# Layer norm coefficients of later input chunks on GpSimd, and the first sequence of the first attention group carried alone behind the last scan

## What was changed

The coefficients of input chunks 2 and 3 move from VectorE to GpSimd, which made those of chunk 1 before; GpSimd's constants move to the start of its queue; ScalarE's zero fill of the value tile moves from the end of layer 0 to its start, and one layer norm of layer 0 behind the first gates of layer 1. In front of attention, the fusion of group 0 and its residual rows stand directly behind the last scans, its coefficients come from GpSimd, the first sequence goes alone through transpose, key and query, the other three follow, the masks of tiles 2 and 3 (queries: 1 to 3) go to GpSimd, and the last affine passes and the first exponents are put into another order.

```diff
@@ -507,48 +510,29 @@
                 pool.tensor_tensor(rows, rows, fb_bc[:, :].unsqueeze(1).to_broadcast([P, TPC, P]),
                                    ALU.add).then_inc(s["xb_r"], 1)
 
-            def second_chunk():
+            def x_coefficients(part, at):
 
                 def after(i):
-                    pool.wait_ge(s["x_ln_p"], i)
-
...
                 after(5)
-                pool.tensor_tensor(r, v, minus_half[:, 0:TPC], ALU.pow).then_inc(s["x_ln_p"], 1)
+                pool.tensor_tensor(r, v, minus_half[:, 0:at.stop - at.start], ALU.pow).then_inc(s["x_ln_p"], 1)
                 after(6)
-                pool.tensor_scalar(x1_co[:, 0, :], r, 2.0, 1.0, ALU.mult, ALU.mult).then_inc(s["x_ln_p"], 1)
-                pool.tensor_tensor(x1_co[:, 1, :], x1_sum[:, :, 0], r, ALU.mult).then_inc(s["x_ln_p"], 1)
+                pool.tensor_scalar(x_co[:, 0, at], r, -2.0, 1.0, ALU.mult, ALU.mult).then_inc(s["x_ln_p"], 1)
+                pool.tensor_tensor(x_co[:, 1, at], x_sum[:, at, 0], r, ALU.mult).then_inc(s["x_ln_p"], 1)
                 after(8)
                 pool.sem_inc(s["x_co_r"], 1)
 
 
-            second_chunk()
-            decay(0, 0, dirs=2)
-            pool.wait_ge(s["fb_in"], 16)
-            add_bias(0)
-            decay(0, 2, dirs=2)
-            decay(0, 4, dirs=2)
-            layer_norm(0, 0)
-            decay(0, 6, dirs=2)
-            layer_norm(0, 1)
-            layer_norm(0, 2)
-            for l in range(1, LAYERS):
-                for j in range(PAIRS):
-                    decay(l, 2 * j)
-                    decay(l, 2 * j + 1)
-                    layer_norm(l, j - 1)
-            layer_norm(LAYERS - 1, PAIRS - 1)
-
-            pool.wait_ge(s["xn_r"], 1)
             pool.wait_ge(s["pool_init"], 4)
             for j in range(4):
...
 
+            x_coefficients(0, slice(0, TPC))
+            decay(0, 0, dirs=2)
+            x_coefficients(1, slice(TPC, 3 * TPC))
+            decay(0, 2, dirs=2)
+            pool.wait_ge(s["fb_in"], 16)
+            add_bias(0)
+            decay(0, 4, dirs=2)
+            layer_norm(0, 0)
+            decay(0, 6, dirs=2)
+            layer_norm(0, 1)
+            layer_norm(0, 2)
+            for l in range(1, LAYERS):
+                for j in range(PAIRS):
+                    decay(l, 2 * j)
+                    decay(l, 2 * j + 1)
+                    layer_norm(l, j - 1)
             LINKS = 8
...
+            coefficients(0, 0)
+            layer_norm(LAYERS - 1, PAIRS - 1)
             add_bias(1)
-            pool.memset(v_z[:, 1, :], 0.0).then_inc(s["vz_odd_z"], 1)
+            own_keys(0)
+            own_queries(0)
             pool.wait_ge(s["bc_in"], 16 * 4)
             skip_rows(0)
             pool.wait_ge(s["bo_r"], 1)
             residual(0)
-            coefficients(0, 0)
+            coefficients(1, 0)
+            pool.memset(v_z[:, 1, :], 0.0).then_inc(s["vz_odd_z"], 1)
             skip_rows(1)
             pool.wait_ge(s["blanked"], 16)
             own_keys(1)
...
+                for t in range(first, TPC):
                     last = turn(dst[:, t * P:(t + 1) * P], xn[:, t, :])
                 last.then_inc(s["xnT_p"], 1)
 
...
+            def keys(g, dst=bank[6], first=0):
                 pe.wait_ge(s["xnT_s"], g + 1)
-                pe.matmul(dst[:, :], wk_s[:, :], xnT[:, :], start=True, stop=True).then_inc(s["k_p"], 1)
-
-            def queries(g, dst=bank[6]):
+                pe.matmul(dst[:, first * P:], wk_s[:, :], xnT[:, first * P:], start=True, stop=True).then_inc(s["k_p"], 1)
+
+            def queries(g, dst=bank[6], first=0):
                 pe.wait_ge(s["k_cols_r"], g + 1 if g >= 2 else g)
-                pe.matmul(dst[:, :], wq_s[:, :], xnT[:, :], start=True, stop=True).then_inc(s["q_p"], 1)
+                pe.matmul(dst[:, first * P:], wq_s[:, :], xnT[:, first * P:], start=True, stop=True).then_inc(s["q_p"], 1)
+
+            def first_sequence():
+
+                pe.wait_ge(s["xn0_r"], 1)
+                turn(bank[7][:, 0:P], xn[:, 0, :]).then_inc(s["xnT0_p"], 1)
+                pe.wait_ge(s["attw_in"], 64)
+                pe.wait_ge(s["xnT0_s"], 1)
+                pe.matmul(bank[1][:, 0:P], wk_s[:, :], xnT[:, 0:P], start=True, stop=True).then_inc(s["kq0_p"], 1)
+                pe.matmul(bank[0][:, P:2 * P], wq_s[:, :], xnT[:, 0:P], start=True, stop=True).then_inc(s["kq0_p"], 1)
...
@@ -925,40 +951,42 @@
                 last.then_inc(s["rank_p"], 1)
 
 
+            fusion(0, bank[0])
             to_rows(LAYERS - 1, STEPS - 2)
-            pe.wait_ge(s["h_ready"], (LAYERS - 1) * STEPS + 2)
-            pe.wait_ge(s["b_r"], LAYERS * STEPS)
-            fusion(0, bank[0])
             to_cols(LAYERS - 1, STEPS - 6)
             to_rows(LAYERS - 1, STEPS - 1)
             to_cols(LAYERS - 1, STEPS - 5)
+            first_sequence()
+            turn_xn(0, bank[7], 1)
             to_cols(LAYERS - 1, STEPS - 4)
-            to_cols(LAYERS - 1, STEPS - 3)
-            to_cols(LAYERS - 1, STEPS - 2)
-            turn_xn(0, bank[0])
-            pe.wait_ge(s["attw_in"], 64)
-            keys(0, bank[2])
-            queries(0, bank[3])
             for n in range(NT):
                 g, t = divmod(n, TPC)
                 step(2 * n)
                 if n == 0:
                     step(1)
-                    to_cols(LAYERS - 1, STEPS - 1)
+                    keys(0, bank[7], 1)
+                    pe.wait_ge(s["n_act"], LAYERS * PAIRS * 3 // 2 - 1)
+                    queries(0, bank[4], 1)
+                    turn_shift(0)
+                    to_cols(LAYERS - 1, STEPS - 3)
+                    pe.wait_ge(s["mask_done"], 2)
+                    pe.wait_ge(s["pool_init"], 8)
+                if n == 1:
+                    exponents_of(0, 0)
+                    to_cols(LAYERS - 1, STEPS - 2)
+                    maxima_of(1, 1)
                     pe.wait_ge(s["bv_c"], 1)
+                    pe.wait_ge(s["q_cols_r"], 1)
                     pe.matmul(bank[4][:, 0:P], bv_cols[:, :], wo_s[:, :], start=True, stop=True).then_inc(s["bvo_p"], 1)
...
                     values(0, bank[5])
-                    pe.wait_ge(s["mask_done"], 2)
-                    pe.wait_ge(s["pool_init"], 8)
...
@@ -1054,6 +1085,11 @@
             act.wait_ge(s["ident_done"], 4)
             act.activation(key[:, :], ident[:, 0:TPC], ACT.Sigmoid)
             zeros = ident[:, :].unsqueeze(1)
+            whole = v_z.shape[2] // P
+            act.activation(v_z[:, 0, 0:whole * P].rearrange("p (n c) -> p n c", c=P), zeros.to_broadcast([P, whole, P]),
+                           ACT.Identity, scale=0.0).then_inc(s["vz_z"], 1)
+            act.activation(v_z[:, 0, whole * P:], ident[:, 0:v_z.shape[2] - whole * P], ACT.Identity,
+                           scale=0.0).then_inc(s["vz_z"], 1)
             act.wait_ge(s["prep_T"], 1)
             act.activation(gate_wT[:, :, 0:P], tiles(bank[0][:, :]), ACT.Identity).then_inc(s["prep_cols"], 1)
...
@@ -1101,23 +1138,28 @@
             def window(l, j, first=0, last=PAIRS, layer0=False):
 
                 gates(l, 2 * j, layer0)
+                if (l, j) == (1, 0):
+                    norm(0, 2)
                 if first <= j - 3 < last:
                     norm(l, 2 * j - 5)
                     affine(l, 2 * j - 6)
                 if not layer0:
                     gates(l, 2 * j + 1)
-                if first <= j - 2 < last and j % 2:
+                final = (l, j) == (LAYERS - 1, PAIRS - 1)
+                if final:
+                    affine(l, 2 * j - 5)
+                if first <= j - 2 < last and j % 2 and not layer0:
                     norm(l, 2 * j - 4)
-                if first <= j - 3 < last:
+                if first <= j - 3 < last and not final:
                     affine(l, 2 * j - 5)
...
@@ -1199,29 +1238,33 @@
 
             norm(LAYERS - 1, STEPS - 5)
             affine(LAYERS - 1, STEPS - 6)
+            act.activation(sums[:, 0:TPC], ident[:, 0:TPC], ACT.Exp)
             norm(LAYERS - 1, STEPS - 3)
+            act.wait_ge(s["xnT0_p"], 1)
+            act.activation(xnT[:, 0:P], bank[7][:, 0:P], ACT.Identity, scale=-1.0).then_inc(s["xnT0_s"], 1)
             affine(LAYERS - 1, STEPS - 5)
+            act.wait_ge(s["kq0_p"], 2)
+            act.activation(q_cols[:, 0, 0:P], bank[0][:, P:2 * P], ACT.Identity, bias=col(R_BQ)).then_inc(s["kq0_r"], 1)
+            xn_cols(0, bank[7], 1)
+            act.wait_ge(s["own0_r"], 1)
+            act.activation(k_cols[:, 0, 0:P], bank[1][:, 0:P], ACT.Identity, bias=col(R_BK)).then_inc(s["kq0_r"], 1)
             affine(LAYERS - 1, STEPS - 4)
             norm(LAYERS - 1, STEPS - 2)
-            affine(LAYERS - 1, STEPS - 3)
-            norm(LAYERS - 1, STEPS - 1)
-            xn_cols(0, bank[0])
-            affine(LAYERS - 1, STEPS - 2)
-            query_cols(0, bank[3])
-            act.wait_ge(s["own0_r"], 1)
-            key_cols(0, bank[2])
```

(130 more changed lines are left out.)

76 lines of the change are left out of this document (33 added, 43 removed).

## The program it belongs to

```python
def _mingru(x, Wz, bz, Wh, bh):            # Wz = Wh = ctx[l], bz = bh = cond[l]
    z = jax.nn.sigmoid(jnp.einsum('bsi,hi->bsh', x, Wz) + bz)
    h_tilde = jnp.tanh(jnp.einsum('bsi,hi->bsh', x, Wh) + bh)
    a = jnp.clip(1.0 - z, CLAMP_LO, CLAMP_HI)
    return _linear_scan(a, z * h_tilde)
...
    for i in range(L):                      # 4 layers, forward and backward
        h_new = _mingru(h, Wz[i], bz[i], Wh[i], bh[i])
        if i > 0:
            h_new = h_new + h
        h = _layernorm(h_new, gamma, beta)
...
    return jnp.einsum('bsi,hi->bsh', h_comb, fusion_W) + fusion_b
...
    q = (src @ Wq + bq).reshape(B, T, N_HEAD, HEAD_DIM)      # 16 heads of 8
    k = (src @ Wk + bk).reshape(B, T, N_HEAD, HEAD_DIM)
    v = (src @ Wv + bv).reshape(B, T, N_HEAD, HEAD_DIM)
    probs = jax.nn.softmax(jnp.einsum('bqhd,bkhd->bhqk', q, k) * scale, axis=-1)
    attn = jnp.einsum('bhqk,bkhd->bqhd', probs, v).reshape(B, T, D_MODEL) @ Wo + bo
    x = _layer_norm(src + attn, ln1_g, ln1_b)
    expert_idx = jnp.remainder(jnp.floor(x @ router_w + router_b).astype(jnp.int32), N_EXPERTS)
    ...                                     # one of 4 experts for each token, then ln2
x = x + _L0_xcond_ref(_layernorm(x, axis=-1), ...)
x = x + _L0_ffn_ref(_layernorm(x, axis=-1), ...)
```

## The kernel as it stood

| | before |
|---|---|
| time, median of 3 runs | 323.79 us (322.49 to 325.87) |
| the profiled execution: its time, its span | 323.0 us, 321.3 us |
| PE (TensorE matmul), busy | 247.2 us, 77% |
| DVE (VectorE), busy | 239.9 us, 75% |
| ACT (ScalarE), busy | 191.0 us, 59% |
| POOL (GpSimd), busy | 169.1 us, 53% |
| chain that ended last, by engine | PE 34%, DVE 30%, POOL 15%, issue 10%, ACT 4% |

### Profiler output for the unedited kernel

How to read it: one execution, slowest core, us unless ns; L and a number is a source line. 1 busy time by engine, 2 the same in 40 slices (tenths; PEclk the granted TensorE clock), 3 DMA queues, 4 the chain that set the end, 5 groups by cost and what they waited for, 6 DMA issues and landing times.

```text
span 321.3 us, 7278 instructions
## 1 busy us (share of the span) xinstructions
PE 247.2 (77%) x2319; PEld 166.8 (52%) x2319; DVE 239.9 (75%) x648; ACT 191.0 (59%) x416; POOL 169.1 (53%) x357
## 2 busy tenths in 40 slices
PE   1674588759687674797799998899899979589950
PEld 1352255436455363364465555456465858489850
DVE  5998697987988897476447497859888878738780
ACT  3385879996996986454756764656556433234410
POOL 2628555665655674712294158557143355745674
PEclk9999859998997998559999999999999997979995
DMA  4799960000000000000000000010025254546600
GB/s 142 200 332 336 336 178 2 0 1 2 0 0 2 2 1 0 2 0 0 2 2 4 2 2 3 17 52 2 2 81 155 75 157 130 160 106 200 173 25 22
DMA packets 22012, 23.37 MB, mean 73 GB/s; under 512 B 1842, under 2 KB 18639, under 8 KB 21975
## 3 DMA queue, kind: packets, MB, share of 16 engines
q1 hardware_dynamic: 20598, 19.72, 21.5%
q0 software_dynamic: 1376, 3.18, 2.8%
HBM read 10.80 MB, written 12.29 MB: 72 GB/s over the span
## 4 chain that ended last, share of the span: by engine, by line
PE 34%; DVE 30%; POOL 15%; issue 10%; ACT 4%; DMA 3%; DVEq 2%; POOLq 1%; SPq 0%; ACTq 0%
PE scores L853 7%; PE bank L902 6%; POOL ln_tmp L490 5%; DVE pair_st L1357 4%; PE bank L707 3%; DVE mneg L1472 3%; DVE early L1351 3%; PE scores L749 2%; PE scores L736 2%; PE scores L869 2%; DVE h_fwd L1640 2%; DVE early L1369 2%; DVE sums L1480 1%; DVE h_bwd L1649 1%; DVE h_bwd L1648 1%
## 5 line engine op out<-in xcount | busy, mean ns | idle before, releaser
L1472 DVE TENSOR_REDUCE mneg<-scores 128x8 bf16<-128x1024 f32 x32 | 38.9, 1220 | 27.9 <-PE scores L853 27.9
L1196 ACT ACTIVATE probs<-scores 128x1024 f32<-128x1024 f32 x32 | 33.0, 1031 | 29.7 <-PE scores L873 29.6
L1351 DVE TENSOR_TENSOR_SCAN early<-a_both,bank 128x512 f32<-128x512 f32 x32 | 38.6, 1210 | 1.9 <-issue 1.4
L465 POOL TENSOR_SCALAR a_both<-early 128x508 f32<-128x508 f32 x32 | 19.6, 612 | 30.3 <-ACT early L1081 26.9
L707 PE MATMUL bank<-ident,early 128*128 128x128 f32 x136 | 24.0, 306 | 5.7 <-ACT h_bwd L1098 2.2
L622 POOL DMA_INDIRECT sorted_rows<-pay,place x16 | 16.2, 1013 | 21.5 <-DVE place L1530 18.0
L749 PE MATMUL scores<-ident,early 128*128 128x128 f32 x64 | 16.4, 322 | 14.2 <-DVE early L1369 14.2
L490 POOL TENSOR_TENSOR ln_tmp<-ln_tmp,minus_half 128x8 f32<-128x8 f32 x16 | 26.4, 1649 | 1.2
L1091 ACT ACTIVATE early<-bank,pair_co 128x128 f32<-128x128 f32 x64 | 24.5, 489 | 2.2 <-POOLq L498 2.2
L1339 DVE SCALAR_TENSOR_TENSOR bank<-early,scores 128x512 f32<-128x512 f32 x28 | 19.3, 689 | 7.9 <-ACT scores L1083 7.0
L1081 ACT ACTIVATE early<-scores,gate_wT 128x512 f32<-128x512 f32 x28 | 19.9, 711 | 8.2 <-PE scores L736 3.2
(11 more groups left out here) (251 smaller groups left out, 697.3 us busy)
## 6 DMA issues: line engine op xcount, KB each, us to landing
sorted_rows<-blank SPq DMA_DIRECT2D x1, 8710.0 KB, 31.9
w_of<-in_L_ffn_W_dram SPq DMA_DIRECT2D x19, 256.0 KB, 2.7
late<-sorted_rows SPq DMA_DIRECT2D x15, 130.0 KB, 2.5
x_rows<-in_x_dram SPq DMA_DIRECT2D x4, 256.0 KB, 3.2
w_s<-in_L_ffn_W_dram SPq DMA_DIRECT2D x4, 256.0 KB, 4.2
x_rows<-sorted_rows SPq DMA_DIRECT2D x4, 130.0 KB, 2.9
ctx_rows<-in_ctx_dram SPq DMA_DIRECT2D x1, 256.0 KB, 3.3
ctx_rows<-in_L_ffn_b_dram SPq DMA_DIRECT2D x1, 256.0 KB, 31.8
```

What stands on the lines that cost most here:

```text
L465: pool.tensor_scalar(a_buf[d][:, (k // 2) % 2, :, keep], tiles(keep_buf[:, i, :])[:, :, keep], CLAMP_HI, CLAMP_LO, ALU.min, ALU.max).then_ ...
L1196: act.activation(probs[:, n % 2, :, :].rearrange("p (i h j) q -> p h i j q", i=2, j=4)[:, h], exp_banks, ACT.Exp, scale=SCALE).then_inc(s[ ...
L1351: dve.tensor_tensor_scan(out_s, a, b, 0.0, ALU.mult, ALU.add).then_inc(s["s_ready"], 1)
L1472: dve.tensor_reduce(mneg[:, n % 2, h::2, 0:4], high_banks if max_at(n, h) else low_banks, AX.X, ALU.max, negate=True).then_inc(s["mx_r"], 1)
```

## Forecast, written ahead of the run

The prediction saw no single engine as the bound where the change acts, but a dependent chain through all, mostly waiting. It summed 323.8 - 9.5 (behind the last scan) - 1.8 (front) = 312.5 us, between 307 and 318.

## Timing with the edit

New time over old: 0.9926, so faster.

| | before | after |
|---|---|---|
| time, median of 20 runs | 322.29 us | 320.78 us |
| ratio of the times, 95% interval | | 0.9926 [0.9902, 0.9951] |
| the profiled execution: its time, its span | 323.0 us, 321.3 us | 319.2 us, 317.5 us |
| DVE, ACT, POOL busy | 239.9, 191.0, 169.1 us | 233.3, 190.3, 178.1 us |
| chain that ended last | PE 34%, DVE 30%, POOL 15% | PE 41%, DVE 23%, POOL 14% |

The change made the kernel 0.74% faster.

The account below looks back on a forecast made before the run.

Parts of the forecast that it names:

- The early residual rows and the lone first sequence: Behind the last scan: residual rows about 5 us earlier, only sequence 0 carried through; first maxima 11 to 12 us earlier.
- the first normalised tile: Behind the last scan, ahead of the first maxima: expected near 124.5 us, after coefficients done near 123.5.
- the masked key: Before the first maxima: masked keys shrink from 2.96 us to a quarter of the columns, estimated 0.7 us.
- the rival that the second sequence still waits for the whole group: Behind the last scan: longer ScalarE queue at low clock, middle gives nothing, front loses 2 us: 326 us; slower 0.04.
- The other half of that rival: In front, layers 0 and 1: the front loses its 2 us, part of the 326 us case; slower 0.04.
- That 9.5 us of it stay: Behind the last scan: of 11 to 12 us, 9.5 kept, as other sequences' work remains before the second sequence's exponents.
- That the front saves 1.8 us: Layer 0 to layer 1's first gates: zero fill and norm moved away; 1.8 us saved of VectorE's 3.13 us idle.
- The delay of the third chunk's normalisation: Layer 0: coefficients of chunks 2 and 3 from a GpSimd chain behind a decay; normalisation some 2 us later.
- VectorE's 3.13 us of idle time at layer 1's start: Before layer 1's first gates: VectorE idles 3.13 us, of which 1.8 us counted as saved.
- The starting point: Whole kernel before the change: 323.8 us, from which the forecast subtracts its two savings.

## Looking back

### Why the prediction was wrong

The measured outcome, 0.74% faster (ratio 0.9926 [0.9902, 0.9951]) where 3.5% was forecast, has one cause on each side of the last scan. The front of the change, which was to save 1.8 us, costs 2.7: put alone into the kernel before, it took 325.5 us against 322.4, ratio 1.0084 [1.0048, 1.0121]. And what the part behind the last scan gains, 10.9 us at the second sequence, is more than half given back from the start of the second group of sequences on (group 1). With both mended (the coefficients of chunks 2 and 3 back on VectorE, the second group's fusion ahead of the last affine pass) the kernel took 314.6 us, ratio 0.9755 [0.9699, 0.9812].

- **The early residual rows and the lone first sequence** were to bring the first maxima 11 to 12 us forward, to 127 to 128 us. The mechanism held and the size was a little off: they came at 130.25 us against 139.09, or 9.4 us earlier counted from the last scan. Up to the first normalised tile the forecast held (124.84 us for 124.5), and the masked key took 0.75 us where 0.7 was estimated; but from there VectorE waited 2.25 us for scores that TensorE formed at a granted clock of 0.64. The work left over for the other sequences did not hold up the second sequence, whose last maxima were 10.9 us earlier from the last scan, so the rival that the second sequence still waits for the whole group fell. The other half of that rival, that the front loses its 2 us, is what happened.
- **That 9.5 us of it stay** was the first step that failed. The forecast looked for the price in the second sequence; it was in the second group. The loop's pace hangs on that group's residual rows: from them to the turn of its normalised rows on TensorE it took 6.87 us before the change and after. Counted from the last scan, the gain fell from 10.9 us to 6.8 us at those rows, to 4.8 us at the fifth sequence and to 4.4 us at the end.
  - Of the first fall, 2.4 us are a wait. TensorE could start the group's fusion only when the last affine pass of the layers had ended (idle 1.04 us, released by ScalarE, at 140.40 us), and that pass, at 139.54 us, was just 1.2 us earlier than before (140.77). The fusion needs only its own chunk, so the wait was one of bank and order: with another bank, ahead of that pass, the rows stood 21.6 us behind the last scan instead of 24.0 (before: 30.8). The other 1.7 us are three operations on constants that VectorE now does between the second sequence and these rows.
  - The second fall, 2.0 us, is TensorE's clock. The same 112 matmuls ahead of the fifth sequence's first maxima took 9.47 us in the kernel before and 9.46 with the early fusion, at full clock, and 11.46 us in the changed kernel, where the granted clock averaged 0.81. They took 11.05 us at 0.85 with both edits, in the order of the early fusion, so the order is not what sets it. Why the clock fell there is not shown: it did in all three profiled executions with the late fusion (the changed kernel and the two that only move the coefficients), in one of the two with the early fusion, and in none of the kernel before or of the front alone.
  - With the early fusion, and full clock in that stretch, 8.5 us stayed to the end. For the changed kernel itself the ratios give 0.9926 / 1.0084 = 0.984 behind the last scan, about 5 us of the 9.5, and by their intervals some 3.7 to 6.5.
- **That the front saves 1.8 us** was the second step that failed, with the wrong sign. The delay of the third chunk's normalisation was forecast at 2 us and measured at 1.72 (17.99 us against 16.27). The error was to net it against VectorE's 3.13 us of idle time at layer 1's start. Layer 0 passes the delay on and enlarges it (2.78 us at the gates of its third pair, 2.74 at its last scan), VectorE then idles 3.88 us in layer 0, and layer 1's first scan waits not for ScalarE's gates but for its decay, which stands in GpSimd's queue behind the coefficients of layer 0's third pair: 41.44 us against 40.05. Moving the zero fill did free ScalarE (the first inflow came at 38.35 instead of 38.64), but it was not what came last any more. With the coefficients back on VectorE that scan started at 38.78, 1.27 us earlier than before the change, so the zero fill's saving was there, and the kernel took 316.6 us; with GpSimd making them ahead of its first decay, at 39.79 and 318.1 us. So the place behind the decay is most of the delay at that scan (1.65 of 2.66 us), not GpSimd as such.
- **The front's full price is not shown piece by piece**: 1.4 us (1.8 us with the front alone) is seen at layer 1's first scan, 2.7 us by the ratio. The rest was not traced to a wait, as the layers of one profiled execution are longer or shorter with TensorE's clock. An estimate that allows for it: the four profiled executions with the changed front reached the last scan at 118.62 and 117.45 us (clock 0.96 up to there), 121.98 (0.92) and 122.68 (0.90), on a straight line about 120.6 at 0.93, where the kernel before has 118.02 and the changed kernel with the coefficients back on VectorE 117.14. That is 2.6 us for the front, near the ratio, and 3.5 us for the coefficients' move.
- **The starting point** was a median of 3 runs; over 20 runs the kernel before takes 322.29 us, so 1.5 us of the 8.3 us between forecast and time lie there.

### What to carry to other kernels

Follow a gain past the first consumer that profits, to the next recurring piece of work that sets the pace, and ask what that one waits for: here a PSUM bank shared with the tail of the previous stage. When work moves to an idle engine, its place in that engine's in-order queue is part of the price; look at what stands ahead of it, and at every later item of that queue that now comes later. Idle time ahead of an instruction can be netted against a delay only if no other input of that instruction is delayed by the same thing. And before a stretch that got longer is put down to its order, compare how long the same instructions took in it.

### What the runs showed of the hardware

An operation of VectorE with one input, on 4 columns, can be held while GpSimd's instructions run: with the front alone a 128x4 integer shift took 3.06 us instead of 0.17 and ended within 0.03 us of GpSimd's 128x2168 zero fill, and the next one took 1.19 us and ended with GpSimd's 128x512 add. Holding GpSimd back restored 0.17 us for both. The Trainium skill, "SBUF — State Buffer", section "Who interferes with whom", says that VectorE and GpSimd share one pair of SBUF ports under an exclusive lock: an operation of VectorE in a mode that uses both of its pairs, which `tensor_scalar` can enter, contends with GpSimd, whichever issues first has the shared pair for the whole instruction, and the other "fully blocks". The two ends that fall together agree with that. By the trace alone, the shift was held through the end of one GpSimd instruction (an add from 126.17 us) and the whole of the next (the zero fill from 127.37 us).

TensorE's granted clock differs between executions of one kernel, and the time goes with it: among the executions of the changed kernel a mean clock of 0.941 went with 317.5 to 319.2 us, and 0.924 to 0.926 with 321.2 to 322.5. The profiled execution had 0.941, that of the kernel before 0.926, which fits its larger gain: 3.8 us of span where the ratio gives 2.4 (0.74% of 322.29).
